# A graph network's first layer: one-hots of 32 steps in one VectorE instruction, block chain half a group later, step keys copied sooner

### Which function is being tuned?

```python
def _L0_gnn_ref(x, edge_src, edge_dst, w1, b1, w2, b2):
    ones = jnp.ones(edge_src.shape[0], dtype=jnp.float32)
    out_deg = jax.ops.segment_sum(ones, edge_src, num_segments=N)
    in_deg = jax.ops.segment_sum(ones, edge_dst, num_segments=N)
    prod = out_deg[edge_src] * in_deg[edge_dst]
    norm = jax.lax.rsqrt(jnp.where(prod == 0, 1.0, prod))
    agg = jax.ops.segment_sum(x[edge_src] * norm[:, None], edge_dst, num_segments=N)
    h = jax.nn.gelu(jnp.einsum('nd,dh->nh', agg, w1) + b1, approximate=False)
    return jnp.einsum('nh,hd->nd', h, w2) + b2
...
h = jnp.maximum(_layernorm(x, axis=-1), 0.0)
x = x + _L0_gnn_ref(h, src, dst, ...)
```

### Which lines change?

One-hots are made for two batches (32 steps) in one instruction, in two buffers of a pair each; the second pair lies in the feature scratch `ws` and in one tile that later holds the flags, group rows and picked nodes. `sum_terms`, `turn_sums`, `scan_block`, `turn_scans`, `keep_slot_rows` and the scatter come up to half a group later. ScalarE copies the halves of the next group's keys behind batches 3 and 7, before behind batch 5 and behind batch 1 of the group itself. Three groups are peeled from the loop, before two. The constant `AHEAD` and the two tiles `grows` and `picked` as tiles of their own go.

```diff
@@ -213,7 +210,11 @@
 
         idx = sb("idx", [P, K, G], i32)
         gat = sb("gat", [P, K, GH, ST, D])
-        flags = sb("flags", [P, 2, KD, SH], bf16)
+        late = sb("flags_group_rows_and_picks", [P, HB * CW])
+        cut_f, cut_g = KD * SH, KD * SH + K * P // 2
+        flags = late[:, 0:cut_f].bitcast(bf16).rearrange("p (r k n) -> p r k n", r=2, k=KD)
+        grows = late[:, cut_f:cut_g].bitcast(f16).rearrange("p (k e) -> p k e", k=K)
+        picked = late[:, cut_g:cut_g + D * JB].rearrange("p (d b) -> p d b", d=D)
         keep8 = flags[:, :, :, :].rearrange("p r k n -> p (r k) n")
         dmp = sb("dmp", [P, KD, ST, GH, D])
 
@@ -231,15 +232,12 @@
         oh = sb("oh", [P, 2, HB // HQ, P, HQ], f16)
         ol = sb("ol", [P, 2, HB // HQ, CW, HQ], f16)
 
-        ow, lw = HB * P // 2, HB * CW // 2
-        spare = ws[:, :, :].rearrange("p j d -> p (j d)")
-
-        def fourth(a, w):
-            return a.bitcast(f16).rearrange("p (q w i) -> p q w i", q=HB // HQ, w=w)
-
-        oh4 = [oh[:, n, :, :, :] for n in range(2)] + [fourth(spare[:, n * ow:n * ow + ow], P) for n in range(2)]
-        ol4 = [ol[:, n, :, :, :] for n in range(2)] + [fourth(spare[:, 2 * ow:2 * ow + lw], CW),
-                                                       fourth(shared[:, aw:aw + lw], CW)]
+        def doubled(a, w):
+            return a.bitcast(f16).rearrange("p (q w i) -> p q w i", q=2 * HB // HQ, w=w)
+
+        oh2 = [oh[:, :, :, :, :].rearrange("p b q w i -> p (b q) w i"),
+               doubled(ws[:, :, :].rearrange("p j d -> p (j d)")[:, 0:HB * P], P)]
+        ol2 = [ol[:, :, :, :, :].rearrange("p b q w i -> p (b q) w i"), doubled(late[:, :], CW)]
         fst = sb("first_targets", [CP, CK])
         fst_k = sb("first_steps", [CP, CK])
         fst_g = sb("first_groups", [CP, HB])
@@ -517,9 +515,9 @@
             def unit(g):
                 body(g, lambda m: not isinstance(g, int) or g >= m, lambda m: not isinstance(g, int) or g + m < NGRP)
 
-            for g in range(2):
+            for g in range(3):
                 unit(g)
-            with eng.Fori(2, NGRP - 2) as g:
+            with eng.Fori(3, NGRP - 2) as g:
                 unit(g)
             for g in range(NGRP - 2, NGRP):
                 unit(g)
@@ -884,10 +882,11 @@
 
                 pool.wait_ge(s_kt, x)
                 gather_chunks(x)
+                if x > 3:
+                    scatter_slots(2 * x - 7)
                 if x >= 3:
                     scatter_slots(2 * x - 6)
-                    scatter_slots(2 * x - 5)
-            for b in range(2 * NGRP - 6, 2 * NGRP):
+            for b in range(2 * NGRP - 7, 2 * NGRP):
                 scatter_slots(b)
 
             def edge_pass(q):
@@ -1053,6 +1052,7 @@
                 nc.scalar.copy(srw[:, h, :], bank(7, AW)).then_inc(s_srw, 1)
 
             keep_keys(0, 0, False)
+            keep_keys(0, 1, False)
 
             def group_of_steps(g, live, more):
                 for n in range(8):
@@ -1064,16 +1064,16 @@
                         i0 = n % 4 * HB + 4 * r
                         nc.scalar.copy(acc[h].rearrange("p j (s i) -> p j s i", s=WN)[:, :, :, i0:i0 + 4],
                                        bank(r, 4 * CW).rearrange("p (u j s) -> p j s u", u=4, s=WN)).then_inc(s_acc, 1)
-                    if n == 1:
-                        keep_keys(g, 1, live(1))
-                    if n == 5 and more(1):
+                    if n == 3 and more(1):
                         keep_keys(g + 1, 0, True)
-                    if n % 4 == 3 and live(1):
-                        keep_slot_rows(2 * g + h - 2, h, g - 1 if live(2) else None)
+                    if n == 7 and more(1):
+                        keep_keys(g + 1, 1, True)
+                    if n % 4 == 3 and (live(2) or live(1) and h):
+                        keep_slot_rows(2 * g + h - 3, 1 - h, g - 2 + h if live(3) or live(2) and h else None)
 
             def last_slot_rows():
-                for h in range(2):
-                    keep_slot_rows(2 * NGRP + h - 2, h, NGRP - 1)
+                for b in range(2 * NGRP - 3, 2 * NGRP):
+                    keep_slot_rows(b, b % 2, b // 2)
 
             dense(act, group_of_steps, last_slot_rows)
             act.wait_ge(s_w, 16 * n_w)
@@ -1210,9 +1210,9 @@
 
             def onehots(to, ids, vals):
 
-                n, w = vals.shape[0], ids.shape[1]
-                return v.tensor_tensor(to, ids.unsqueeze(1).to_broadcast([n, HB // HQ, w, HQ]),
-                                       vals.rearrange("p (q i) -> p q i", i=HQ).unsqueeze(2).to_broadcast([n, HB // HQ, w, HQ]),
+                n, w, q = vals.shape[0], ids.shape[1], vals.shape[1] // HQ
+                return v.tensor_tensor(to, ids.unsqueeze(1).to_broadcast([n, q, w, HQ]),
+                                       vals.rearrange("p (q i) -> p q i", i=HQ).unsqueeze(2).to_broadcast([n, q, w, HQ]),
                                        ALU.is_equal)
 
             def step_onehots(ahead):
@@ -1369,27 +1369,29 @@
             dve.wait_ge(s_kpl, 16)
 
             def group_of_steps(g, live, more):
-                for n in range(8):
-                    h, b = n // 4, n % AHEAD
+                for n in range(0, 8, 2):
+                    h, b = n // 4, n // 2 % 2
                     if n % 4 == 0:
                         dve.wait_ge(s_key, 2 * g + h + 1)
-                    if live(1) or n >= AHEAD:
-                        dve.wait_ge(s_stb, 32 * g + 4 * (n + 1 - AHEAD))
-                    for to, ids, f in ((oh4[b], iota_hi[:, :, :], 0),
-                                       (ol4[b][:, :, 0:J * WN, :], iota_r[:, 0:J * WN, :], 1),
-                                       (ol4[b][:, :, J * WN:CW, :], iota_r[:, J * WN:CW, :], 2)):
-                        last = onehots(to, ids, keys[:, f, n * HB:n * HB + HB])
-                    last.then_inc(s_soh, 1)
-                    if n == 1 and more(1):
+                    if live(1) or n >= 4:
+                        dve.wait_ge(s_stb, 32 * g + 4 * n - 8)
+                    for to, ids, f in ((oh2[b], iota_hi[:, :, :], 0),
+                                       (ol2[b][:, :, 0:J * WN, :], iota_r[:, 0:J * WN, :], 1),
+                                       (ol2[b][:, :, J * WN:CW, :], iota_r[:, J * WN:CW, :], 2)):
+                        last = onehots(to, ids, keys[:, f, n * HB:(n + 2) * HB])
+                    last.then_inc(s_soh, 2)
+                    if n == 0 and more(1):
                         mask_sources(g + 1)
-                    if n % 4 == 2 and live(1):
-                        scan_block(2 * g + h - 2, h, is_at(g, 1) and h == 0, live(2))
-                    if n % 4 == 3 and (live(1) or h):
-                        sum_terms(2 * g + h - 1, 1 - h, live(2) or live(1) and h)
+                    if n % 4 == 0 and (live(2) or live(1) and h):
+                        scan_block(2 * g + h - 3, 1 - h, is_at(g, 1), live(3) or live(2) and h)
+                    if n % 4 == 0 and live(1):
+                        sum_terms(2 * g + h - 2, h, live(2))
 
             def last_blocks():
+                scan_block(2 * NGRP - 3, 1, False, True)
+                sum_terms(2 * NGRP - 2, 0, True)
+                sum_terms(2 * NGRP - 1, 1, True)
                 scan_block(2 * NGRP - 2, 0, False, True)
-                sum_terms(2 * NGRP - 1, 1, True)
                 scan_block(2 * NGRP - 1, 1, False, True)
 
             dense(dve, group_of_steps, last_blocks)
@@ -1831,33 +1833,35 @@
 
             def group_of_steps(g, live, more):
                 for n in range(8):
-                    h, b = n // 4, n % AHEAD
+                    h, b, q = n // 4, n // 2 % 2, n % 2 * HB // HQ
                     pe.wait_ge(s_soh, 8 * g + n + 1)
                     for r in range(4):
                         if live(1) or n > 0:
                             pe.wait_ge(s_acc, 32 * g + 4 * n + r - 3)
                         for c in range(4 * r, 4 * r + 4):
-                            last = nc.tensor.matmul(bank(r)[:, c % 4 * CW:c % 4 * CW + CW], oh4[b][:, c // HQ, :, c % HQ],
-                                                    ol4[b][:, c // HQ, :, c % HQ],
+                            last = nc.tensor.matmul(bank(r)[:, c % 4 * CW:c % 4 * CW + CW], oh2[b][:, q + c // HQ, :, c % HQ],
+                                                    ol2[b][:, q + c // HQ, :, c % HQ],
                                                     start=True, stop=True)
                         last.then_inc(s_stb, 1)
                     if n == 1 and more(1):
                         turn_keys(g + 1, True)
                     if n % 4 == 0 and (live(1) or h):
                         begin_block(2 * g + h - 1, 1 - h, live(2) or live(1) and h)
+                    if n % 4 == 1 and live(1):
+                        turn_sums(2 * g + h - 2, h)
                     if n % 4 == 1 and (live(1) or h):
                         end_block(2 * g + h - 1, 1 - h)
```

(13 more changed lines are left out.)

### What does the profiler show before the change?

The page is one execution under the profiler, slowest core; times in us unless marked ns, Lnnn a source line. Parts: engine busy times, 40 slices in busy tenths (PEclk is TensorE's granted clock), DMA queues, the critical chain, the costliest instruction groups (busy, mean ns, idle before and its releaser), DMA issues. The chain is left out here.

```text
span 8381.2 us, 176484 instructions
## 1 busy us (share of the span) xinstructions
PE 6868.8 (82%) x51048; PEld 4996.3 (60%) x51048; DVE 5536.9 (66%) x10388; ACT 1881.6 (22%) x4847; POOL 5697.9 (68%) x5699
## 2 busy tenths in 40 slices
PE   4788867778778738988888789999998699999995
PEld 3677745555555526666666456666666366666663
DVE  9999976666666665555555466666666476666664
ACT  0577723333333310000000211111111211111110
POOL 2212267777777767777777677777777677777777
PEclk9999979999999969999999899999999899999998
DMA  4400026555555524444444434444444344444443
GB/s 184 175 16 16 14 82 152 153 151 152 151 152 150 153 63 136 136 133 130 129 132 130 133 108 125 119 123 120 119 120 118 117 127 122 119 120 121 120 121 85
DMA packets 798777, 1011.06 MB, mean 121 GB/s; under 512 B 354371, under 2 KB 392131, under 8 KB 795812
## 3 DMA queue, kind: packets, MB, share of 16 engines
q1 hardware_dynamic: 502038, 606.66, 23.9%
q0 software_dynamic: 182464, 194.54, 12.8%
q10 hardware_dynamic: 114198, 208.88, 6.6%
HBM read 624.18 MB, written 385.31 MB: 120 GB/s over the span
## 5 line engine op out<-in xcount | busy, mean ns | idle before, releaser
L911 POOL DMA_INDIRECT gat<-node_table,idx x2640 | 2605.9, 987 | 840.7 <-issue 749.1
L911 POOL DMA_INDIRECT gat<-typed_table,idx x2640 | 2572.5, 974 | 868.9 <-issue 747.8
L1955 PE MATMUL ps<-big 128*128 128x320 bf16 x14700 | 2268.9, 306 | 158.6 <-DVE big L1421 106.7
L1955 PE MATMUL ps<-shared,big 128*128 128x320 bf16 x14700 | 2082.3, 300 | 254.1 <-DVE big L1441 199.7
L1955 PEld LDWEIGHTS ps<-shared,big 128*128 128x128 bf16 x14700 | 1426.7, 98 | 931.2 <-DVE big L1441 286.8
L1955 PEld LDWEIGHTS ps<-big 128*128 128x128 bf16 x14700 | 1455.3, 100 | 750.6 <-DVE big L1421 135.5
L1009 ACT COPY dmp<-ps 128x256 f32<-128x256 f32 x1568 | 580.4, 370 | 2576.6 <-PE ps L1973 2555.9
L2019 PE MATMUL ps<-ident,gat 128*128 128x128 f32 x3136 | 619.3, 280 | 483.4 <-DMA gat<-node_table,idx 241.6
L1434 DVE SCALAR_TENSOR_TENSOR picked_nodes<-node_ids,nodes_in_groups,ps 128x320 f32<-128x320 f32 x980 | 529.3, 540 | 672.7 <-PE ps L1955 433.2
L1558 DVE TENSOR_TENSOR_SCAN scn<-flags,scn,ps 128x256 f32<-128x256 bf16 x1176 | 872.7, 742 | 149.0 <-PE ps L2019 147.1
L2019 PEld LDWEIGHTS ps<-ident,gat 128*128 128x128 f32 x3136 | 391.8, 142 | 718.8 <-issue 697.7
(11 more groups left out here) (314 smaller groups left out, 7455.1 us busy)
## 6 DMA issues: line engine op xcount, KB each, us to landing
big<-node_masks SPq DMA_DIRECT2D x686, 320.0 KB
scan_rows<-dmp ACTq DMA_DIRECT2D x784, 256.0 KB
flags<-keep_and_type_rows SPq DMA_DIRECT2D x784, 128.0 KB
node_masks<-big SPq DMA_DIRECT2D x245, 320.0 KB, 2.2
spread_table<-tsl SPq DMA_DIRECT2D x101, 576.0 KB
shared<-spread_table SPq DMA_DIRECT2D x196, 288.0 KB
gat<-node_table,idx POOLq DMA_INDIRECT x2640
gat<-typed_table,idx POOLq DMA_INDIRECT x2640
```

The source lines that it names most:

```text
L911: nc.gpsimd.indirect_dma_start(gat[:, k, g // ST, g % ST, :], None, table[:, :], bass.IndirectOffsetOnAxis(ap=idx[:, k, g:g + 1], axis=0)) ...
L1955: last = nc.tensor.matmul(product_bank(q, n), by[:, tile_of(q, n), a, :], rows[:, t, a, :, :].rearrange("p d b -> p (d b)"), start=a == 0 ...
```

### How long did it take before?

| | before |
|---|---|
| time, median of 3 runs | 8385.47 us (8382.34 to 8390.72) |
| the profiled execution | 8382.97 us, span 8381.2 us |
| stretch 236 to 1070 us: TensorE busy | 709.42 us |
| VectorE busy | 776.07 us |
| ScalarE busy | 588.30 us |
| GpSimd busy | 202.77 us |
| granted clock of TensorE in it | 1.00 |

### What was predicted before the run?

TensorE's loop with ScalarE was taken to bound the group: 21.24 - 1.56 + 0.30 = 19.98 us, 1.26 us less, 45 us over 36 groups, minus about 3 us at the ends, about 42 us; 8343 us, range 8322 to 8366.

### Did it help?

Run time went down by 0.55%.

The changed kernel took 8337.42 us (median of 4 runs, 8334.0 to 8342.05) against 8384.96 us for the kernel before in the same comparison: a ratio of 0.9945, 95% interval 0.9932 to 0.9959, or 47.5 us less. The forecast was 8343 us in 8322 to 8366. The profiled execution spans 8334.4 us.

The account below looks back on a forecast made before the run.

Parts of the forecast that it names:

- two to four: Key copies on ScalarE: the change makes them two to four batches sooner, so TensorE's 1.56 us wait a group goes.
- VectorE's own work near 19.0 us: Dense loop after the change: twelve VectorE instructions a group dropped, estimated 12 x 0.07 = 0.84 us, from near 19.8 us.
- a wait of 1.46 us a group: VectorE before the change: 52.4 us in 36 places waiting for a block's end, so its own work is near 19.8 us.
- hidden behind TensorE: Dense loop: the estimated 0.84 us a group saved on VectorE brings no gain, since TensorE's loop with ScalarE sets the group.
- the 0.30 us that it charged: TensorE: the transpose of a block's sums moves to where TensorE is busy, charged 0.15 us twice a group.
- the delay of half a group only makes a wait loose that goes anyway: VectorE's wait for a block's end, about 1.46 us a group, goes with TensorE's key wait; the delay also loosens it.
- The 3 us set aside for start and end: Loop ends: one longer tail of blocks and a first pair of one-hots two batches at a time give back about 3 us.
- a lock between pairs and buffers: Two pair buffers: TensorE waits for whole pairs, VectorE for their release; 21.2 us a group, 8389 us; chance of slower 0.04.

### Why was the prediction right in its number and wrong in two steps?

**The main cause.** Before, TensorE stood 57.7 / 37 = 1.56 us in every group ahead of the transposes of the next keys, because ScalarE copied the last half of the old keys so late. The change copies both halves two batches sooner (the prediction had two to four), the wait goes, and the steady group falls from 21.23 us to 19.67 to 19.72, by 1.55 us on average. With the keys late again and the rest of the change kept, the wait was back with 1.57 us a group. The gain exists only with the other two parts in place: one-hots made for pairs of batches (32 steps an instruction), and the block chain, from a block's sums to its scatter, half a group later. With the keys copied sooner and nothing else the kernel took 8447.8 us; with early keys and the delayed chain but one-hots of 16 steps 8403.9; with keys and pairs but the old chain 8512.3; with chain and pairs but late keys 8425.1; with all three 8337.4. All four with one or two parts missing were slower than the kernel before (8385), and so was the delayed chain alone (8411.8). The pairs alone were not run.

**Right: what bounds the group.** The prediction put TensorE and ScalarE ahead of VectorE, and VectorE's own work near 19.0 us after the change. In the changed kernel VectorE waits 0.35 us a group for a freed buffer; with every shorter idle time and late start (an instruction here normally starts 0.08 us before the last one ends) 0.66 us of a 19.67 us group are not its work, so 19.0 us are, and it is not the bound. The same count gives 19.8 us before, which the prediction also had, though by a wait of 1.46 us a group that averages in one of 7.1 us behind the loop; the wait in the steady groups was (52.4 - 7.1) / 35 = 1.29 us.

**Wrong: that the time saved on VectorE is "hidden behind TensorE".** Once the keys are early, 16-step one-hots leave VectorE at 19.8 to 19.9 us, above TensorE's 19.67. (By the prediction's sum TensorE came to 19.98 us, just above VectorE's 19.8 without the pairs; the 0.30 us that it charged and that did not show made the difference.) VectorE then sets the pace and hardly pauses, and GpSimd's indirect DMAs, which gather the chunk rows and scatter the block rows, get in late: 21.6 us for a scatter in the kernel with the keys alone, 9.5 us for a gather in that with keys and chain, against 0.97 us beside an idle VectorE. Every second group then stalls: ScalarE has no free row buffer, or VectorE no chunk rows. The pairs take VectorE below TensorE, it waits 0.35 us a group, and in the steady groups GpSimd's DMAs take 1.2 to 3.7 us.

That late DMAs cost the time, and not the work on VectorE as such, is shown by the 16-step kernel with early keys and delayed chain in which TensorE got ten matmuls more a group: 8375.9 us, 28 us faster with more work. VectorE's work was the same 19.8 us, but TensorE set the pace again with 20.49 us a group; the DMAs between 300 and 1000 us fell from 521 to 266 us, and VectorE's waits for chunk rows from 54.3 to 3.5 us. Why the DMAs get in sooner once VectorE is held back is open: they do not wait for its pause, as those in the steady groups of the changed kernel end 0.84 to 0.87 us behind a one-hot that another follows within 0.01 us. The pairs are worth 66.5 us beside the other two parts, not nothing.

**Wrong: that the delay of half a group only makes a wait loose that goes anyway.** With pairs VectorE reaches a block's sum before TensorE has ended the block. With the early keys and the pairs but without the delay it waited 2.6 us in each half, TensorE then 2.3 us for the next pair, and the kernel took 8512.3 us. Part of that is TensorE's clock: its granted clock was 0.91 between 600 and 1000 us, against 1.00 in the changed kernel, and the 25 matmuls of a block part took up to 3.9 us there, instead of 2.2.

**Sizes and luck.** The transpose of the block sums, charged with 0.30 us a group, did not show beside the 1.56 us that went. The 3 us set aside for start and end were nearer 10: a chunk gather of 13.86 us among the first groups (10.46 before) and one of 9.03 us behind it had put the changed kernel 7.9 us back by the fifth key transposes, and behind the loop's last block sum the next stage starts 15.6 us later, before 13.9. The 33 groups between gave 51.1 us, and the next stage begins 43.0 us sooner (1038.48 against 1081.46). The two misses in size cancel, so part of how near the number came is luck: 42 us were forecast. The two profiled executions differ by 46.8 us; the 3.8 us left lie in later stages and were not followed.

**The other side.** The prediction's way to a slower kernel was a lock between pairs and buffers. It did not come in the changed kernel, but it is near: take the delay or the early keys away and TensorE waits for pairs, 2.3 or 1.2 us at a time.

### What carries over to other kernels?

Before a wait is taken out, ask which engine will set the pace then, and what runs beside it: with TensorE's wait for the keys removed alone the kernel was 64 us slower, as VectorE, which had waited in its shadow, ran through, single DMAs of GpSimd took up to 27.4 us beside it, and ScalarE and VectorE waited for those. A change of several parts can be worth more than its parts: take them apart in both directions before calling one of them idle. Look at the length of GpSimd's indirect DMAs whenever VectorE runs close to full: a row of 21 us where others have one shows a stall that the shares of busy time do not.

### What did the runs show of the hardware?

GpSimd's indirect DMA instruction took 0.97 to 1.00 us in the kernel whose VectorE paused 2.6 us in each half, 1.2 to 3.7 us beside one that waited 0.35 us a group, and up to 27.4 us beside one that ran one-hot comparisons almost without pause. In the loops of all eight kernels 630 of these instructions took more than 1.05 us, and every one of them ended 0.83 to 0.88 us after a one-hot comparison of VectorE had ended, none behind a scan, a reduction or a copy. VectorE then paused (by more than 0.15 us) in only 151 of the 630 cases. The Trainium skill, "SBUF — State Buffer", section "Who interferes with whom", says that a VectorE instruction with two SBUF inputs contends with a GpSimd instruction that reads SBUF; the one-hot comparison has two SBUF inputs and the indirect DMA is given its row numbers in SBUF, and the ends here agree. The same section of the Trainium skill has it, of VectorE's 2-port modes, that whoever issues first gets the shared ports for its whole instruction and the other blocks. If one-hot comparisons did the same, a DMA would get in at the end of one; but the scatter of 21.61 us saw 34 VectorE instructions start, scans and reductions that read PSUM among them, before it got in, so the end of one instruction was not enough. Which ends let GpSimd in is not settled: in the kernel before its DMAs took 1.23 to 1.58 us, group after group, beside a VectorE that paused 1.3 us once in a group, and a single scatter among the first groups took 17.9 us.
